# Inverse deviations by a power on GpSimd in a fused FFN, attention, FFN kernel

## What was changed

VectorE ends a norm's work with the mean and variance. GpSimd adds epsilon, negates the mean, raises the sum to the power -1/2 and multiplies the two, for all norms alike; the set `FAST` is gone, and so are the Newton steps. The addition of the bias to the block's rows follows the inverse deviation on GpSimd, where it preceded it. The planner's costs for the norms are set lower, so its plan is made anew.

```diff
-FAST = {("ln1a", 0), ("ln1a", 1), ("ln2a", 0), ("ln3a", BLOCKS - 1)}
...
-DVE_STEP = {"ln1a": 2.0, "ffn": .75, "ln2a": 2.0, "q": 1.25, "kv": 1.0, "proj": .75,
-            "ln3a": 2.0, "ffn3": .8, "mT": .3, "sel": .75, "yT": 1.9, "max": .25}
+DVE_STEP = {"ln1a": 1.6, "ffn": .75, "ln2a": 1.6, "q": 1.25, "kv": 1.0, "proj": .75,
+            "ln3a": 1.6, "ffn3": .8, "mT": .3, "sel": .75, "yT": 1.9, "max": .25}
...
-POOL_STEP = {"max": 1.5, "ln1a": 5.4, "ln2a": 4.1, "ln3a": 5.4, "q": 1.2}
+POOL_STEP = {"max": 1.5, "ln1a": 2.9, "ln2a": 1.6, "ln3a": 2.9, "q": 1.2}
...
                 for t in range(TILES):
                     ins = v.bn_aggr(mv[ln][:, t, :], stats[ln][:, t, :])
-                linked(ins)
-                linked(v.tensor_scalar(var_eps[ln][:, :], mv[ln][:, :, 1], EPS, None, ALU.add))
-                linked(v.tensor_scalar(guess_bits[ln][:, :], var_eps[ln][:, :].bitcast(i32), 1, None,
-                                       ALU.logical_shift_right))
-                guess = v.tensor_scalar(rstd[ln][:, :].bitcast(i32), guess_bits[ln][:, :], -1.0, RSQRT_BITS,
-                                        ALU.mult, ALU.add)
-                if not fast:
-                    guess.then_inc(mv_ready[n], 1)
-                    return
-                linked(guess)
-                a, b = newton[ln][:, 0, :], newton[ln][:, 1, :]
-                for _ in range(3):
-                    linked(v.tensor_tensor(a, rstd[ln][:, :], rstd[ln][:, :], ALU.mult))
-                    linked(v.scalar_tensor_tensor(b, a, -0.5, var_eps[ln][:, :], ALU.mult, ALU.mult))
-                    linked(v.scalar_tensor_tensor(rstd[ln][:, :], b, 1.5, rstd[ln][:, :], ALU.add, ALU.mult))
-                v.scalar_tensor_tensor(shift[ln][:, :], mv[ln][:, :, 0], -1.0, rstd[ln][:, :], ALU.mult, ALU.mult
-                                       ).then_inc(rstd_ready[n], 1)
+                ins.then_inc(mv_ready[n], 1)
...
-            linked(v.tensor_scalar(bias_half[:, :], bias_in[:, :], 0.5, None, ALU.mult))
-            dot(bias_ready)
+            v.tensor_scalar(bias_half[:, :], bias_in[:, :], 0.5, None, ALU.mult).then_inc(bias_ready, 1)
...
             def with_bias(dst, src, ready):
+                pool.wait_ge(bias_ready, 1)
                 g.tensor_tensor(dst[:, :, :], src[:, :, :],
...
                 pool.wait_ge(mv_ready[n], seen(mv_ready[n]))
-                a, b = newton[ln][:, 0, :], newton[ln][:, 1, :]
+                g.tensor_scalar(var_eps[ln][:, :], mv[ln][:, :, 1], EPS, None, ALU.add).then_inc(pool_chain, 1)
                 g.tensor_scalar(shift[ln][:, :], mv[ln][:, :, 0], -1.0, None, ALU.mult).then_inc(pool_chain, 1)
-                for step in range(3):
-                    pool.wait_ge(pool_chain, seen(pool_chain))
-                    g.tensor_tensor(a, rstd[ln][:, :], rstd[ln][:, :], ALU.mult).then_inc(pool_chain, 1)
-                    pool.wait_ge(pool_chain, seen(pool_chain))
-                    g.tensor_tensor(b, a, var_eps[ln][:, :], ALU.mult).then_inc(pool_chain, 1)
-                    pool.wait_ge(pool_chain, seen(pool_chain))
-                    g.tensor_scalar(a, b, -0.5, 1.5, ALU.mult, ALU.add).then_inc(pool_chain, 1)
-                    pool.wait_ge(pool_chain, seen(pool_chain))
-                    g.tensor_tensor(rstd[ln][:, :], rstd[ln][:, :], a, ALU.mult).then_inc(pool_chain, 1)
+                pool.wait_ge(pool_chain, seen(pool_chain, 2))
+                g.tensor_tensor(rstd[ln][:, :], var_eps[ln][:, :], minus_half[:, :], ALU.pow).then_inc(pool_chain, 1)
                 pool.wait_ge(pool_chain, seen(pool_chain))
                 g.tensor_tensor(shift[ln][:, :], shift[ln][:, :], rstd[ln][:, :], ALU.mult
                                 ).then_inc(rstd_ready[n], 1)
...
+            g.memset(minus_half[:, :], -0.5).then_inc(pool_chain, 1)
+            pool.wait_ge(pool_chain, seen(pool_chain))
...
-            pool.wait_ge(bias_ready, 1)
...
                 if name == "ln1a":
+                    inverse_deviation(1, m)
                     pool.wait_ge(x_loaded[j], 16)
                     with_bias(xb[m], x_sb[j], xb_ready)
-                    if (name, j) not in FAST:
-                        inverse_deviation(1, m)
-                elif name == "ln2a" and (name, j) not in FAST:
+                elif name == "ln2a":
                     inverse_deviation(2, m)
                 elif name == "ln3a":
+                    inverse_deviation(3, m)
                     pool.wait_ge(x2_ready, seen(x2_ready))
                     with_bias(x2b, x_sb[j], x2b_ready)
-                    if (name, j) not in FAST:
-                        inverse_deviation(3, m)
```

More of the change, by code:

```diff
@@ L27 @@
 HALVED = (0, UNITS - 1)
-FAST = {("ln1a", 0), ("ln1a", 1), ("ln2a", 0), ("ln3a", BLOCKS - 1)}
 EPS = 1e-5
-RSQRT_BITS = float(0x5F3759DF)
 SCALE = 1.0 / float(np.sqrt(HD))
@@ L481, in macaron_program @@
         yT, z3T = sb("yT", [P, BLK]), sb("z3T", [P, BLK])
-        stats, mv, rstd, var_eps, guess_bits, newton, shift = {}, {}, {}, {}, {}, {}, {}
+        minus_half = sb("minus_half", [P, TILES])
+        stats, mv, rstd, var_eps, shift = {}, {}, {}, {}, {}
         for n in (1, 2, 3):
@@ L486, in macaron_program @@
                 rstd[n, m], var_eps[n, m] = sb(f"rstd{n}{m}", [P, TILES]), sb(f"var_eps{n}{m}", [P, TILES])
-                guess_bits[n, m] = sb(f"guess_bits{n}{m}", [P, TILES], i32)
                 shift[n, m] = sb(f"shift{n}{m}", [P, TILES])
-                newton[n, m] = sb(f"newton{n}{m}", [P, 2, TILES])
         dve_dot, act_dot = sb("dve_dot", [1, 64]), sb("act_dot", [1, 64])
@@ L899, in dot, with statistics @@
                 v.memset(dve_dot[:, dots[0]:dots[0] + 1], 0.0).then_inc(s, 1)
-            def statistics(src, n, m, fast):
+            def statistics(src, n, m):
                 ln = n, m
@@ L959, in do @@
                     dve.wait_ge(x_loaded[j], 16)
-                    statistics(x_sb[j], 1, m, ("ln1a", j) in FAST)
+                    statistics(x_sb[j], 1, m)
                 elif name == "ln2a":
-                    statistics(x_sb[j], 2, m, ("ln2a", j) in FAST)
+                    statistics(x_sb[j], 2, m)
                 elif name == "ln3a":
-                    statistics(x_sb[j], 3, m, ("ln3a", j) in FAST)
+                    statistics(x_sb[j], 3, m)
             turns = [0]
```

## The computation

```python
def _layernorm(x, axis=-1, eps=1e-05):
    m = jnp.mean(x, axis=axis, keepdims=True)
    v = jnp.var(x, axis=axis, keepdims=True)
    return (x - m) / jnp.sqrt(v + eps)
...
x = L0_attn_x                                    # (4, 1024, 128) float32
x = x + 0.5 * ffn(_layernorm(x), w_freq_real, w_freq_imag, bias)
x = x + attention(_layernorm(x), Wc_down, Wq_up, Wkv_up, Wc_proj)
x = x + 0.5 * ffn(_layernorm(x), w_freq_real, w_freq_imag, bias)
# ffn(z)       = real(ifft(fft(z) @ (w_real + i w_imag))) + bias
# attention(z) : causal, 16 heads of 8, one key and value head shared by all
```

## Baseline

| what | value |
| --- | --- |
| median of 3 runs | 606.11 us (603.43 to 607.79) |
| span of the profiled execution | 606.1 us |
| TensorE (PE) busy | 578.7 us, 95% |
| VectorE (DVE) busy | 477.9 us, 79% |
| ScalarE (ACT) busy | 383.4 us, 63% |
| GpSimd (POOL) busy | 106.7 us, 18% |
| granted TensorE clock, 0 to 38 us | 0.74 |
| granted TensorE clock, 38 to 100 us | 0.86 |
| granted TensorE clock, 100 to 500 us | 1.00 |

### Its profile

The page is one execution under the profiler, slowest core; times in us unless marked ns, Lnnn a source line. Parts: engine busy times, 40 slices in busy tenths (PEclk is TensorE's granted clock), DMA queues, the critical chain, the costliest instruction groups (busy, mean ns, idle before and its releaser), DMA issues.

```text
span 606.1 us, 13190 instructions
## 1 busy us (share of the span) xinstructions
PE 578.7 (95%) x5101; PEld 325.6 (54%) x5101; DVE 477.9 (79%) x1186; ACT 383.4 (63%) x834; POOL 106.7 (18%) x383
## 2 busy tenths in 40 slices
PE   7867999999999999999999999999999999999998
PEld 6754664645454555555464645555555545553347
DVE  3747698988899899997989899988788979874113
ACT  2323227685677487785778685867585776767851
POOL 4203031020021242210212314100003030101200
PEclk7769599999999999999999999999999999998999
DMA  6011101000100110011000110111000100000000
GB/s 182 4 60 55 80 18 46 3 21 21 68 23 21 30 40 21 19 49 40 22 21 21 48 38 4 38 49 40 6 38 3 38 3 18 3 2 2 18 1 19
DMA packets 16977, 18.67 MB, mean 31 GB/s; under 512 B 2427, under 2 KB 14555, under 8 KB 16915
## 3 DMA queue, kind: packets, MB, share of 16 engines
q1 hardware_dynamic: 16243, 17.47, 8.7%
q10 hardware_dynamic: 672, 0.36, 0.2%
HBM read 11.90 MB, written 5.24 MB: 28 GB/s over the span
## 4 chain that ended last, share of the span: by engine, by line
PE 84%; ACT 7%; DVE 5%; issue 2%; DMA 1%; POOL 0%; ACTq 0%; SPq 0%; DVEq 0%
PE o_ps L774 22%; PE s1p L724 21%; PE st L748 20%; PE st L752 5%; PE s1p L727 5%; PE misc L655 4%; ACT probs L868 4%; PE st L760 2%; PE misc L650 2%; ACT z L850 2%; DVE mx_pair L1037 1%; PE misc L685 1%; DMA wkv<-in_w_kv 1%; DVE mx L1037 1%; ACTq L826 0%
## 5 line engine op out<-in xcount | busy, mean ns | idle before, releaser
L868 ACT ACTIVATE probs<-st 128x512 f32<-128x512 f32 (+2 forms) x640 | 311.5, 565 | 146.7 <-PE st L752 99.8
L1037 DVE TENSOR_REDUCE mx_pair<-s1p 128x1 f32<-128x512 f32 (+3 forms) x432 | 261.1, 660 | 40.8 <-PE s1p L724 25.2
L724 PE MATMUL s1p<-k_sb,q_sb 72*128 72x512 bf16 (+3 forms) x768 | 226.0, 334 | 4.2 <-issue 3.1
L748 PE MATMUL st<-q_sb,k_sb 75*128 75x512 bf16 (+3 forms) x768 | 221.3, 330 | 4.5 <-ACT probs L868 2.2
L774 PE MATMUL o_ps<-probs,v_sb 128*32 128x512 f32 (+3 forms) x1536 | 145.0, 495 | 0.0
L1037 DVE TENSOR_REDUCE mx<-s1p 128x2 f32<-128x256 f32 (+2 forms) x192 | 104.2, 594 | 22.5 <-PE s1p L727 21.4
L724 PEld LDWEIGHTS s1p<-k_sb,q_sb 72*128 72x128 bf16 x768 | 74.9, 100 | 81.6 <-DVE mx_pair L1037 25.2
L748 PEld LDWEIGHTS st<-q_sb,k_sb 75*128 75x128 bf16 x768 | 74.1, 98 | 73.6 <-ACT probs L868 28.6
L752 PE MATMUL st<-causal,ident 128*128 128x128 bf16 x512 | 102.5, 221 | 0.0
L727 PE MATMUL s1p<-ident,causal 128*128 128x128 bf16 x512 | 101.8, 223 | 0.0
L774 PEld LDWEIGHTS o_ps<-probs,v_sb 128*32 128x32 f32 x1536 | 40.2, 109 | 68.3 <-issue 60.3
(11 more groups left out here) (115 smaller groups left out, 366.5 us busy)
## 6 DMA issues: line engine op xcount, KB each, us to landing
q_sb<-q_parts_dram SPq DMA_DIRECT2D x31, 288.0 KB
q_parts_dram<-q_parts SPq DMA_DIRECT2D x24, 128.0 KB
x_sb<-in_x SPq DMA_DIRECT2D x8, 256.0 KB, 4.6
out<-out_sb SPq DMA_DIRECT2D x8, 256.0 KB, 2.3
q_sb<-mT SPq DMA_DIRECT2D x14, 24.0 KB
const<-in_consts SPq DMA_DIRECT2D x1, 320.0 KB, 5.0
q_sb<-q_parts SPq DMA_DIRECT2D x5, 32.0 KB
q_sb<-q_parts ACTq DMA_DIRECT2D x4, 32.0 KB
```

The costliest lines, as they stand in the source:

```text
L724: last = mm(ps[:, e * width:(e + 1) * width], queries[:, h0 + e, at:at + P], k_sb[0:ROWS, b, lo:lo + width], start=True, stop=not diagonal)
L748: last = mm(ps[:, e * w:(e + 1) * w], k_sb[0:ROWS_MAX, b, P * ki:P * ki + P], q_sb[0:ROWS_MAX, slot, c, h0 + e, first:BLK], start=True, st ...
L868: nc.scalar.activation(probs[:, s % PROBS, h0:h0 + per, 0:w], st[n % 3][:, 0:per * w].rearrange("p (e w) -> p e w", e=per), ACT.Exp, scale ...
L1037: v.tensor_reduce(dst, s1p[n % 3][:, 0:heads * width].rearrange("p (e w) -> p e w", e=heads), axis=AX.X, op=ALU.max, negate=True).then_inc ...
```

## On the chip

The edit saved 1.5% of the run time.

The changed kernel takes 596.77 us (596.07 to 597.10, 4 runs) against 606.08 us (603.43 to 607.79, 4 runs): a ratio of 0.985 with a 95% interval of 0.982 to 0.987, 9.3 us less. The profiled executions span 594.3 and 606.1 us, 11.8 us apart; by their spans and clocks the first lies at the fast end of its kernel's times and the second towards the slow end, so their difference is a little more than that of the medians.

The account below looks back on a forecast made before the run. The prediction took TensorE to bound the middle, leaving the gain to the chains at both ends: 606.1 - 2.7 (tail) - 1.1 (start) - 0.3 (middle) = 602.0 us, with 598.0 to 606.5 us for 8 times in 10.

Parts of the forecast that it names:

- the start: Block 1's first norm: rows begun 1.5 us after the aggregate instead of 2.60, on the chain; gain 1.1 us.
- the tail: Last block's final norm: lower planner costs drop 48 warming matmuls at 57 ns before the transposition; gain 2.7 us.
- the middle: 200 to 300 us: TensorE busy 99.23 of 100 us, so freed VectorE and GpSimd operations gain only 0.3 us.
- VectorE has slack: Middle of the kernel: norms run on engines with slack, so VectorE's three freed operations per norm count within 0.3 us.
- The other side: Ways the change could lose: a worse plan or a slow power; slower by over 1% had chance 0.07.
- a worse order: Middle: the plan made anew adds fillers or orders the two sweeps worse; 1% of 500 us lost, 608 us.
- a power of several microseconds: Both ends: each microsecond above 1 us on GpSimd adds directly; at 4 us the time is about 607 us.

## Looking back

### Why the prediction was wrong

The forecast was 602.0 us, a gain of 4.1 us, in a range from 598.0 up, with a chance of 0.16 for faster by over 1%. The gain was 9.3 us, 1.5%. The step that failed is the 0.3 us for everything between the start and the tail, with the reason that the middle was full and VectorE had slack. The runs put about 3.4 us there: some 1.7 us from the new order, and some 1.7 us from the new code beyond the start's 1.0 us. With the clock, which had no term, went another 1.5 us or so. The main cause of the outcome is the plan made anew, 5.0 us: a tail 3.3 us shorter, forecast at 2.7, and an order ahead of it 1.7 us shorter, which the forecast did not have.

The measured outcome in one sum, from executions at the same mean granted clock of 0.977: the kernel before took 604.5 us; the new code under the old plan 601.8, 2.7 us less; with 48 warming matmuls fewer in its tail 598.5, 3.3 us less; the changed kernel, with the new order ahead of the tail as well, 596.8, 1.7 us less. That is 7.7 us, though each figure rests on two to five executions. Some 1.5 us of the 9.3 are left for the clock. By medians over all executions the three steps are 3.6, 3.4 and 2.1 us, with the clock in them.

- **The tail, forecast 2.7 us.** Right. The number of warming matmuls between the last norm and its transposition follows from the planner's costs; it fell from 156 to 108, and the stretch from the last projection to the end from 15.7 to 13.1 us. With the new code under the old plan the kernel took 602.2 us, and 598.8 when just 12 warm items of four matmuls were taken from its tail. Most of this did not need the power: with the planner's new costs and the old Newton steps, a kernel slower elsewhere, the same stretch took 13.6 us.
- **The start, forecast 1.1 us.** Right in size, but not by its working. The new chain was reckoned at 1.5 us behind the aggregate and took 2.1, since the power takes 1.04 us, so block 1's first norm gained 0.5 us and not 1.1. The change touches three norms there, and together they gave 1.0 us: with only these three put back on VectorE, the first maxima tile came at 35.54 us and not at 34.56, and the kernel took 597.5 us, 0.75 more. That the size fits is in part luck. The traces of the kernel before and the changed one show 2.0 us up to this tile; the rest is the clock, as VectorE could take up TensorE's product of the weights at 13.24 us and not at 14.02, after the same instructions of TensorE, which had run at half clock up to 11.9 us in the one and throughout in the other.
- **The middle, forecast 0.3 us.** This is the step that failed. It was read from one window, 200 to 300 us, where TensorE was busy for 99.23 us, and that window was taken for all of 500 us. Between 180 and 380 us TensorE was busy for 196.41 us before and 199.52 after. The same 196.41 came out with the new code and the old plan, so this gain is the order's: the old order has TensorE wait for ScalarE at four transpositions, up to 0.9 us each and 2.8 in all, with the old norm as with the new.
- **VectorE has slack, the forecast's reason for pricing its freed operations at next to nothing.** TensorE was busy for 99.23 us from 200 to 300 us, so there it cost nothing, but it is false between 37 and 60 us: there the chain of waits runs over VectorE, and three operations on four numbers held up a reduction, and TensorE behind it, for 1.23 us. From the first maxima tile to the one that waits for block 1's queries it took 23.81 us before and 22.41 with the new code under the old plan.
- **The clock.** It had no term at all. In the two profiled executions TensorE was busy at half the granted clock, 1.2 in place of 2.4 GHz, for 35.3 us before and 21.7 us after. Half of the difference, 6.8 us, is more than the clock was worth: executions of the kernel before at a mean clock of 0.980 were only 5 us shorter than the profiled one at 0.966 (601.0 and 601.3 us against 606.1), and the changed kernel at 0.980 was 7 us shorter still (594.3). The kernels with the power reached 0.977 or more in 16 of 25 executions, the kernel before in 7 of 29, so the change seems to raise the clock; how is not shown.
- **The stretch at half clock behind the longest wait.** Its cause is shown: with 48 warming matmuls in the 3.1 us wait for block 1's queries, in which it begins, the clock from 52 to 76 us was 1.00 and not 0.72, and the kernel before gained 5.2 us. The Trainium skill (TensorE: Matmul & The Clock Gate, HAM oscillation — how this bites in real kernels) reckons the penalty of such DMA waits as half of the throttled time; by that the 13.7 us at half clock would cost 6.8 us, an estimate. The 5.2 us that filling the wait gained is somewhat less. That the stretch was 10.2 us in the changed kernel cannot be credited to the change, as two kernels with the same instructions up to that point had 13.7 and 10.2 us.
- **The other side.** The forecast named a worse order as the danger, at 608 us, and a power of several microseconds. The power took 1.04 us. The order was better, but the danger was there: with the new costs under the old Newton steps the kernel took 623.3 us, 17.5 more. TensorE then waited up to 2.0 us at the transpositions, and its clock fell to half for two stretches of 10.2 us.

### What to carry to other kernels

Where a planner lays out the order from a table of costs, a faster step pays twice, in its own chain and in the plan, and the second part was the larger here (5.4 of 9.3 us by the medians); the two must go together, as the costs alone lost 17.5 us. Look first for what needs no faster step: in the kernel before, TensorE was at its warming matmuls for another 2.2 us when the rows of the last norm were ready. One full window of the bounding engine does not speak for the others: read every stage, and above all the one where the bounding engine waits for a transfer. A wait of 3 us on TensorE cost more than its own length again in clock behind it, and dummy matmuls inside it took that away. Where the mean granted clock differs between executions of one kernel, compare executions at the same clock before a trace's clock is credited to a change.

### What the hardware showed that was not expected

- A power of two fp32 tiles of 128x4 on GpSimd took 1.04 us, as the mean of 24 (25.0 us in sum), where a multiplication of the same shape took 0.20 to 0.21 us. The group, from the changed kernel's lines (busy us, mean ns, idle before):

```profile
L1078 POOL TENSOR_TENSOR rstd<-var_eps,minus_half 128x4 f32<-128x4 f32 x24 | 25.0, 1040 | 2.0
...
L1080 POOL TENSOR_TENSOR shift<-shift,rstd 128x4 f32<-128x4 f32 x24 | 4.8, 201 | 1.9
```

  A multiplication of only four elements per partition still took 0.2 us, and the power 0.84 us more. The Trainium skill (GPSIMD Engine Reference, 3.1 Elementwise — side-by-side cycle accounting) names two software dispatch hops per instruction on GpSimd; no run here separates them within the 0.2 us.
- One idle wait of 3.12 us on TensorE came with 13.7 us at half the granted clock, which began inside it and went on although TensorE was busy for 12.6 of them. With the new code under the old plan TensorE was busy for all of the 13.6 us from 57.8 to 71.4 us, at half clock throughout.
- The same kernel's executions differ by 6 us (602.8 to 608.9 in 19 runs), and the longer ones mostly had the lower mean granted clock: the shortest a span of 601.0 us at 0.980, the longest 607.1 at 0.966. The kernel before and the changed one give TensorE the same instructions for the first 30 us, and yet the clock came back at 11.9 us in the one and at 18.3 in the other.
